# Scores by Exp, a sixth split down product, x2 ahead of the comparison, and two low parts on GpSimd

### What does this kernel compute?

```python
s = sigmoid(router_in @ W_router.T)
_, topk_idx = top_k(s + router_bias, 2)
s_sel = take_along_axis(s, topk_idx, axis=1)
gates = where(denom > 1e-9, s_sel / (denom + 1e-9), 1/2)   # denom = sum of s_sel
for e in range(8):
    h = gelu(x_flat @ r_w1[e].T)
    routed_out += h @ r_w2[e].T * gates_full[:, e:e+1]
out = (shared_out + routed_out) / 4                        # x2 = x1 + out
...
y = x @ W.T + fc_bias + z + b                              # z: low rank, x3 = x2 + gelu(y)
```

### Which lines change?

Five things are changed together. The scores of groups 1 to 7 are computed with Exp of the negated input, and VectorE makes 1 / (1 + score) of them; ScalarE then loads the table that holds Ln and Exp ahead of the scores and keeps it for the inverses, where it loaded the Sigmoid table and then this one. The down product of expert 1 becomes a sixth split product, with its high copy on ScalarE and its low part on GpSimd, beside that of expert 2. On TensorE the products of up 6, up 7, the low-rank, the shared and the route products come ahead of expert 1's down product, and no longer behind it. On VectorE x2 (residual2) is made ahead of the comparison and no longer after the count, the effective weights come first, and the low part of x (x_low) comes after the gates. The step that multiplied a mask of chosen experts is folded into scalar_tensor_tensor; hidden, a tile of its own, now shares x_decay's.

```diff
-MIDDLE = (2, 3, 4, 5, 6)
+MIDDLE = (1, 2, 3, 4, 5, 6)
...
+FIRST_STEPS = 12
+GATE_STEPS = 14
+KEPT_STEP = 7
...
             def scores(g):
...
-                nc.scalar.activation(score_rows[:], route_bank(g)[:, 0:S], ACT.Sigmoid, bias=route_cond[:, g:g + 1])\
-                    .then_inc(score_rows_ready, 1)
+                if g == 0:
+                    nc.scalar.activation(score_rows[:], FIRST_ROUTE[:, 0:S], ACT.Sigmoid, bias=route_cond[:, 0:1])\
+                        .then_inc(score_rows_ready, 1)
+                else:
+                    nc.scalar.activation(score_rows[:], ROUTE[:, 0:S], ACT.Exp, scale=-1.0, bias=minus_cond[:, g:g + 1])\
+                        .then_inc(score_rows_ready, 1)
...
                 if g >= 1 and nxt:
-                    load_table("natural_log_exp_and_others")
                     inverses(g + 1)
...
                 if nxt:
-                    load_table("sigmoid_and_others")
+                    load_table("natural_log_exp_and_others")
                     scores(g + 1)
...
-            def first_low(g):
-                k = E * g + MIDDLE[0]
-                pool.wait_ge(gated_hi_ready, NM * (g - 1) + 1)
+            def first_low(g, i):
+                k = E * g + MIDDLE[i]
+                pool.wait_ge(gated_hi_ready, NM * (g - 1) + i + 1)
...
                 split_x1(g + 1)
                 if g >= 1:
-                    first_low(g)
+                    first_low(g, 0)
+                    first_low(g, 1)
...
+            def sigmas(g):
                 link = gate_link(g, 0)
                 dve.wait_ge(score_ready, g + 1)
+                link(nc.vector.tensor_scalar(t8["risen"][:], sc, 1.0, None, ALU.add))
+                link(nc.vector.reciprocal(t8["sigma"][:], t8["risen"][:]))
...
-                link(nc.vector.tensor_scalar(t8["chosen"][:], t8["above"][:], 2.0, None, ALU.is_lt))
-                link(tt(t8["kept"][:], t8["chosen"][:], sc, ALU.mult))
+                link(nc.vector.scalar_tensor_tensor(t8["kept"][:], t8["above"][:], 2.0, score_of(g), ALU.is_lt, ALU.mult))
...
             def start(g):
                 nxt = g + 1 < GROUPS
-                if APART < g + 2 < GROUPS:
-                    x_low(g + 2)
+                effective(g)
                 turn_scores(g)
+                sigmas(g)
+                residual2(g - 1)
                 compare(g)
-                effective(g)
                 count(g)
-                residual2(g - 1)
                 shared(g, 0)
                 divisors(g)
                 shared(g, 1)
                 chosen_gates(g)
                 gates_out(g)
-                if g + 2 == APART:
-                    x_low(APART)
+                if APART <= g + 2 < GROUPS:
+                    x_low(g + 2)
                 if nxt:
                     normalize(g + 1)
...
                 expert(g, 4)
                 expert(g, 5)
-                gated_low(g, 1)
                 expert(g, 6)
                 gated_low(g, 2)
                 gated_low(g, 3)
                 expert(g, 7)
                 gated_low(g, 4)
+                gated_low(g, 5)
...
-                    if e == 2 and g >= 1:
+                    if e == 1 and g >= 1:
+                        up(g, 6)
                         up(g, 7)
                         if nxt:
                             lowrank(g + 1)
                             shared_up(g + 1, 0)
                             route(g + 1)
                     expert_down(g, e)
-                    if e + 5 < (E if g == 0 else E - 1):
+                    if e + 5 < (E if g == 0 else E - 2):
                         up(g, e + 5)
```

More of the change, by code:

```diff
@@ L35 @@
 SMALL = INDEX + 2
-GATE_STEPS = 13
-KEPT_STEP = 6
+FIRST_STEPS = 12
+GATE_STEPS = 14
+KEPT_STEP = 7
 SETUP_STEPS = 8
@@ L87, in build @@
         route_cond = sb("route_cond", [128, GROUPS])
+        minus_cond = sb("minus_cond", [128, GROUPS])
         x_all = sb("x_all", [128, B * S])
@@ L105, in build @@
         scaled_cum = sb("scaled_cum", [128, GB * PAD])
-        hidden = sb("hidden", [128, N])
+        hidden = x_decay
         x1 = [sb(f"x1_{p}", [128, N]) for p in range(2)]
@@ L112, in build @@
         score = sb("score", [128, S])
-        t8 = {n: sb(n, [128, GB, E]) for n in ("biased", "above", "chosen", "kept", "even", "gate_a")}
+        t8 = {n: sb(n, [128, GB, E]) for n in ("risen", "sigma", "biased", "above", "kept", "even", "gate_a")}
         t1 = {n: sb(n, [128, GB]) for n in ("denom", "empty2", "divisor", "inv_denom")}
-        pairs = {n: sb(n, [128, GB, E, E]) for n in ("lead", "beaten")}
+        lead = sb("lead", [128, GB, E, E])
+        beaten = lead
         gate_cols = sb("gate_cols", [128, S])
@@ L150, in cand_of @@
         def cand_of(g):
-            return hidden if g == 2 else inp_cand
+            return x3 if g == 2 else inp_cand
         def route_bank(g):
@@ L206, in build, with steps_behind @@
         block = ctx.enter_context(nc.Block())
+        def steps_behind(g):
+            return FIRST_STEPS + GATE_STEPS * (g - 1) if g else 0
         def side(h):
@@ L339, in scores @@
                 if g == 0:
-                    act.wait_ge(route_cond_ready, 1)
+                    act.wait_ge(route_cond_ready, 2)
                 else:
                     act.wait_ge(score_ready, g)
-                nc.scalar.activation(score_rows[:], route_bank(g)[:, 0:S], ACT.Sigmoid, bias=route_cond[:, g:g + 1])\
-                    .then_inc(score_rows_ready, 1)
+                if g == 0:
[4 more added lines that the diff above has]
+                        .then_inc(score_rows_ready, 1)
             def split_x1(g):
@@ L482, in new_infos @@
                 else:
-                    pool.wait_ge(gate_step, GATE_STEPS * (g - 1) + KEPT_STEP)
+                    pool.wait_ge(gate_step, steps_behind(g - 1) + KEPT_STEP)
                 nc.gpsimd.tensor_tensor(new_info[:], cand_of(g)[:], inv_sum[:], ALU.mult).then_inc(new_info_ready, 1)
@@ L511, in gate_total @@
                 nc.gpsimd.tensor_tensor(gate_sum[:], forget[g % 2][:], inp_of(g)[:], ALU.add).then_inc(gate_sum_ready, 1)
-            def first_low(g):
-                k = E * g + MIDDLE[0]
-                pool.wait_ge(gated_hi_ready, NM * (g - 1) + 1)
+            def first_low(g, i):
+                k = E * g + MIDDLE[i]
+                pool.wait_ge(gated_hi_ready, NM * (g - 1) + i + 1)
                 if g >= 2:
                     pool.wait_ge(down_mm, k - E + 1)
-                nc.gpsimd.tensor_tensor(gated_lo[0][:], h_gated[k % NH][:], gated_hi[0][:].bitcast(F32), ALU.subtract)\
+                nc.gpsimd.tensor_tensor(gated_lo[i][:], h_gated[k % NH][:], gated_hi[i][:].bitcast(F32), ALU.subtract)\
                     .then_inc(first_lo_ready, 1)
@@ L530, in _ @@
                 if g >= 1:
-                    first_low(g)
-            first_low(GROUPS - 1)
+                    first_low(g, 0)
+                    first_low(g, 1)
+            first_low(GROUPS - 1, 0)
+            first_low(GROUPS - 1, 1)
         @block.vector
@@ L649, in link, with score_of, compare @@
                     if wait:
-                        dve.wait_ge(gate_step, GATE_STEPS * g + done)
+                        dve.wait_ge(gate_step, steps_behind(g) + done)
                 return link
-            def compare(g):
+            def score_of(g):
+                return t8["sigma"][:] if g else sc
+            def sigmas(g):
                 link = gate_link(g, 0)
                 dve.wait_ge(score_ready, g + 1)
+                link(nc.vector.tensor_scalar(t8["risen"][:], sc, 1.0, None, ALU.add))
+                link(nc.vector.reciprocal(t8["sigma"][:], t8["risen"][:]))
+            def compare(g):
+                link = gate_link(g, 2 if g else 0)
                 if g == 0:
+                    dve.wait_ge(score_ready, 1)
                     dve.wait_ge(consts_loaded, 16)
-                link(tt(t8["biased"][:], sc, per_expert(route_bias), ALU.add))
+                link(tt(t8["biased"][:], score_of(g), per_expert(route_bias), ALU.add))
                 others = t8["biased"][:].unsqueeze(2).to_broadcast([128, GB, E, E])
                 own = t8["biased"][:].unsqueeze(3).to_broadcast([128, GB, E, E])
-                link(tt(pairs["lead"][:], others, own, ALU.subtract))
-                link(tt(pairs["beaten"][:], pairs["lead"][:], margin.unsqueeze(1).to_broadcast([128, GB, E, E]), ALU.is_ge))
+                link(tt(lead[:], others, own, ALU.subtract))
+                link(tt(beaten[:], lead[:], margin.unsqueeze(1).to_broadcast([128, GB, E, E]), ALU.is_ge))
             def count(g):
-                link = gate_link(g, 3)
-                link(nc.vector.tensor_reduce(t8["above"][:], pairs["beaten"][:], AX.X, ALU.add))
-                link(nc.vector.tensor_scalar(t8["chosen"][:], t8["above"][:], 2.0, None, ALU.is_lt))
-                link(tt(t8["kept"][:], t8["chosen"][:], sc, ALU.mult))
+                link = gate_link(g, 5 if g else 3)
```

(20 more changed lines are left out.)

### What did one profiled run look like?

The page is one execution under the profiler, slowest core; times in us unless marked ns, Lnnn a source line. Parts: engine busy times, 40 slices in busy tenths (PEclk is TensorE's granted clock), DMA queues, the critical chain, the costliest instruction groups (busy, mean ns, idle before and its releaser), DMA issues.

```text
span 219.3 us, 2999 instructions
## 1 busy us (share of the span) xinstructions
PE 211.3 (96%) x878; PEld 141.8 (65%) x878; DVE 183.5 (84%) x383; ACT 174.4 (80%) x298; POOL 54.2 (25%) x48
## 2 busy tenths in 40 slices
PE   8989999999989899999999999999999999999993
PEld 8646364476756667676766767676767856675662
DVE  3797989998899968988889878989789798992684
ACT  2898797938879689996899788996799848954872
POOL 1002063222540226222260225321270225100100
PEclk9999999999999999999999999999999999999999
DMA  6990092006300265002900146002920147004701
GB/s 190 354 312 4 20 318 86 1 10 248 140 0 0 84 185 205 3 0 95 357 22 3 55 145 275 0 3 90 288 94 3 51 135 289 0 3 140 304 27 69
DMA packets 10128, 25.27 MB, mean 115 GB/s; under 512 B 1408, under 2 KB 3456, under 8 KB 9984
## 3 DMA queue, kind: packets, MB, share of 16 engines
q1 hardware_dynamic: 9680, 24.81, 32.8%
q10 hardware_dynamic: 432, 0.27, 0.5%
HBM read 22.45 MB, written 2.62 MB: 114 GB/s over the span
## 4 chain that ended last, share of the span: by engine, by line
ACT 34%; PE 20%; DVE 15%; DMA 15%; issue 10%; POOL 3%; SPq 3%; DVEq 0%; POOLq 0%; ACTq 0%
ACT L286 11%; DMA gates<-gate_dram 8%; ACT gated_hi L380 7%; DMA gate_dram<-gate_T 5%; ACT bank L367 5%; DVE h_gated L705 3%; PE bank L1097 3%; PE bank L1048 3%; PE bank L935 3%; POOL x_decay L498 3%; PE bank L937 3%; PE bank L936 3%; ACT silu L356 2%; DMA small<-in_small 2%; ACT gate_sum L319 2%
## 5 line engine op out<-in xcount | busy, mean ns | idle before, releaser
L935 PE MATMUL bank<-x_hi,w_hi 128*128 128x512 f32 x105 | 54.5, 519 | 0.3 <-DVE w_lo L807 0.3
L286 ACT ACT_TABLE_LOAD x38 | 48.8, 1283 | 1.4 <-PEq L1227 0.7
L705 DVE TENSOR_TENSOR h_gated<-bank,gates 128x512 f32<-128x512 f32 x56 | 37.3, 682 | 6.4 <-DMA gates<-gate_dram 4.0
L936 PE MATMUL bank<-x_hi,w_lo 128*128 128x512 f32 x105 | 41.1, 392 | 0.0
L937 PE MATMUL bank<-x_lo,w_hi 128*128 128x512 f32 x105 | 41.1, 391 | 0.0
L367 ACT ACTIVATE bank<-bank 128x512 f32<-128x512 f32 x56 | 32.4, 582 | 10.0 <-PE bank L937 9.3
L1048 PE MATMUL bank<-h_shared,w_down 128*128 128x512 f32 x64 | 30.2, 596 | 0.3 <-DVE h_shared L695 0.2
L1097 PE MATMUL bank<-h_gated,w_down 128*128 128x512 f32 x58 | 29.5, 596 | 0.4 <-DVE h_gated L705 0.4
L935 PEld LDWEIGHTS bank<-x_hi,w_hi 128*128 128x128 f32 x105 | 19.7, 188 | 13.8 <-issue 8.7
L936 PEld LDWEIGHTS bank<-x_hi,w_lo 128*128 128x128 f32 x105 | 19.8, 188 | 10.2 <-issue 7.4
L695 DVE SCALAR_TENSOR_TENSOR h_shared<-silu,bank 128x512 f32<-128x512 f32 x32 | 21.6, 678 | 3.7 <-ACT silu L356 3.4
(11 more groups left out here) (159 smaller groups left out, 375.3 us busy)
## 6 DMA issues: line engine op xcount, KB each, us to landing
gates<-gate_dram SPq DMA_DIRECT2D x32, 512.0 KB, 5.4
out_T<-out_sb SPq DMA_DIRECT2D x7, 256.0 KB, 2.0
x_all<-in_xT SPq DMA_DIRECT2D x1, 1280.0 KB, 9.5
u_in<-in_uD SPq DMA_DIRECT2D x8, 128.0 KB, 3.1
x_all<-in_xT SPq DMA_DIRECT2D x3, 256.0 KB, 4.2
w_raw<-in_r1T SPq DMA_DIRECT2D x1, 512.0 KB, 5.7
w_down<-in_r2T SPq DMA_DIRECT2D x1, 512.0 KB, 7.6
gate_dram<-gate_T SPq DMA_DIRECT2D x8, 64.0 KB
```

What stands on the lines that cost most here:

```text
L286: nc.scalar.preload_act_table_set(name)
L705: tt(h_gated[k % NH][:], UP[e][:], gates[g % 2][:, e * N:(e + 1) * N], ALU.mult).then_inc(h_gated_ready, 1)
L935: nc.tensor.matmul(out, w_hi[:, w, :], hi, start=True, stop=False)
L936: nc.tensor.matmul(out, w_lo[:, w, :], hi, start=False, stop=False)
```

### What were the times without the change?

| | |
|---|---|
| Time, median of 3 runs | 221.77 us (221.04 to 222.25) |
| The profiled execution | 221.11 us, span 219.3 us, granted clock 1.0 |
| TensorE matmuls (PE) | busy 211.3 us, 96% of the span |
| VectorE (DVE) | 183.5 us, 84% |
| ScalarE (ACT) | 174.4 us, 80% |
| of it table loads (L286) | 38, of 1283 ns each |
| GpSimd (POOL) | 54.2 us, 25% |
| Gated high copies on ScalarE (L380) | 35, of 614 ns each |
| Gated low parts on GpSimd (L518) | 7, of 1375 ns each |
| Gated low parts on VectorE (L721) | 28, of 682 ns each |

### What was predicted before the run?

TensorE was taken to bound the steady groups; the split's 1.2 us would mostly go to new waits for x3. About zero in five groups, -0.3 us in the last two and -0.1 us in group 1 gave 221.4 us, range 219.5 to 223.5.

### Did it help?

The edit cost 3.7% of the run time.

The changed kernel takes 229.78 us (median of 4 runs, 229.55 to 230.16), against 221.42 us for the kernel before beside it: a ratio of 1.0369 with a 95% interval of 1.0336 to 1.0402. It is slower by 8.4 us, where 221.4 us and no clear change was forecast.

The account below looks back on a forecast made before the run.

Parts of the forecast that it names:

- TensorE bounds the steady groups: Steady groups of 25.0 us: TensorE's products follow without a gap; the split saves 0.17 us in each of seven groups.
- about 0.1 us is gained net: Group 1: the 1.1 us wait for x2 goes, but expert 1's 0.69 us now comes behind the x3 wait.
- -0.3 us in the last two: Last two groups: the split's saving of 0.17 us per group stays, -0.3 us, while five other groups come to about zero.
- The rival in the prediction: Six groups: the wait for x3 grows to 0.6 us each, 3.6 us, giving 224.2 us; chance of slower 0.26.

### Why was the prediction wrong?

**The outcome.** The change makes the kernel 8.4 us slower (221.4 to 229.8 us), and the main cause is the sixth split with the order of TensorE's work that it needs. With these and the second low part on GpSimd taken back, the time falls from 229.78 to 225.12 us, so they cost 4.7 us of the 8.4; put on top of the Exp scores alone, they cost 5.0 us (223.78 to 228.77 us). The largest piece stands in group 1, which takes 29.2 us with them and 26.8 us without. The Exp scores alone (with the folded mask and the shared tiles) cost 2.2 us, and VectorE's new order 1.3 us more.

**What was right.** The table loads fell from 38 to 32 and ScalarE's busy time by 3.6 us, and none of the variants is faster than the kernel before, so it was worth nothing to the time, as forecast. The low-rank products do come to wait for x3 in every steady group, by 0.29 us, which is the size that was forecast (0.1 to 0.3 us), and the wait for x2 in group 1 is gone.

**The step that failed first: "TensorE bounds the steady groups", carried over to the changed kernel.** The prediction took a group as TensorE's sum of work, less 0.17 us for the split, plus one new wait, that for x3, and got about zero. The groups grew by 0.55 us. Two terms were missing. TensorE waits another 0.22 to 0.27 us for the inputs of the shared experts' down products, which VectorE now makes behind the comparison; with x2 put back behind the count this wait is gone. And TensorE's step between split products is 0.233 us instead of 0.2305 us; over the 75 such products of a group that is 0.15 to 0.18 us, about what the split saves. So 0.29 + 0.27 + 0.15 - 0.17 = 0.54 us in one such group, and what else changed in TensorE's steps cancels to within 0.1 us. The step is as long with the scores alone (0.2326 us), so it isn't the split's. What lengthens it, placement of tiles or another thing, was not tried.

Behind both waits stands VectorE. TensorE was without gaps before, but VectorE's stream was nearly as long: in a steady group it idled 1.37 us ahead of the candidate (inp_cand, a step of the next group's recurrence), and 1.5 us in four shorter waits. The change gives VectorE two more steps for the scores, for which the prediction had no term (alone they put x2 off by 0.28 us in a steady group), moves the comparison behind x2 and its low parts behind more of the gelus, and lets one step stand 0.47 us beside a GpSimd operation, while TensorE comes sooner to what it needs from VectorE. From there a group is a circle through VectorE, as its stream and the waits read: last down product, x2, comparison, candidate, the next x1, x3, low-rank products, down products. With x2 first, the circle shows as the waits for x3 and the shared products; with x2 put back behind the count it shows as a wait for x2 of 0.28 us, and a steady group still takes 25.6 us. The prediction priced the one wait that it saw and not the lateness of the stream behind it.

**The step "about 0.1 us is gained net" in group 1.** It was 2.1 us lost. The prediction set the wait for x2 that goes (1.1 us) against expert 1's product, which now comes behind the wait for x3. That much held: the one wait went, and the other grew by 1.2 us, from 0.73 to 1.95 us. What it had no term for is the clock: behind the longer wait the granted clock fell from 1.00 to 0.50, and the low-rank products with the six products behind them took 3.77 us instead of 2.22 us, 1.55 us more. With the split and its order taken back and all else kept, the wait is 1.0 us, the mean granted clock of the span 1.00, and the group takes 26.8 us instead of 29.2. Nor did it have what makes group 1 differ in VectorE's stream: the low parts of the down weights are made there, once, in 1.74 us straight ahead of x3. That they make the wait long is read from the stream; no kernel was run with that step at another place.

**The step "-0.3 us in the last two" groups** (groups 6 and 7 were to keep what the split saves). Group 6 lost 1.5 us (25.1 instead of 23.6 us) and group 7 with the end 3.0 us. In group 6 TensorE waits 1.2 us for the shared products, 0.2 us before, and 0.4 us for x3. In group 7 the gates are on the path, since no recurrence of a next group stands between; the waits of the kernel before showed it (VectorE waits once, 4.0 us, for the gates), and the prediction didn't price it. The comparison behind x2 makes the gates 4.86 us behind x2 instead of 3.04 us, and the wait 5.83 us. With x2 put back behind the count alone, the wait is 3.7 us, group 7 with the end takes 25.8 us, and the kernel takes 227.12 us. The split adds to the end as well: with it on top of VectorE's order, group 7 and the end take 28.0 instead of 26.7 us, with a new wait of 1.1 us for a low part that VectorE now makes after expert 6.

**The rival in the prediction** (the wait for x3 grows to 0.6 us in each of six groups, 3.6 us, which gives 224.2 us) had the right sign. Its sum is close to the 3.5 us that were measured, but by luck: five of the waits were 0.28 to 0.41 us and one, in group 1, 1.95 us, and most of the loss lay elsewhere.

**Can the split be had without its order of TensorE's work?** Not with its low part where it is: with expert 1's product split and TensorE's order as before, the kernel took 249.52 us, since TensorE then waits 12.9 us in seven waits for the low part that stands third in GpSimd's queue. A low part made elsewhere was not tried.

**What stays open:** the longer step of the split products; how the cost of the split divides between the product itself, TensorE's order, GpSimd's second low part and the later low parts on VectorE; and what would be left if the low parts of the down weights, and the step that stands beside GpSimd, were moved. Each part was tried with the Exp scores in place; the split was not tried without them.

### What carries over to other kernels?

A gapless engine tells what bounded the kernel before, not what will bound it: when a change makes that engine faster or moves its work, look first at the idle time of the second engine in the same stretch, and follow the circle of waits through one whole period. Work that stands between an early producer and a late consumer covers a wait, so price a move by the wait it uncovers, and by the clock if that wait grows long. Look at the first and last periods by themselves: the first can hold steps that are done only once, and the last has less to cover a wait with. A saving that needs an operand from the end of a slow queue brings the new order with it, and both go on the bill.

### What did the runs show of the hardware?

A TensorE wait of 1.95 us, in a group where its only other wait was 0.12 us, was followed by a granted clock of 0.50 (1.2 GHz) from 64 to 67 us and 1.00 (2.4 GHz) from 68 us on. A wait of 1.64 us at the same place was not, in the profiles of two kernels, with x2 alone put back and with VectorE's whole order put back (1.00 from 60 to 69 us); nor was the wait of 1.0 us with the split taken back (mean granted clock of the span 1.00).

A VectorE step of 128x4 elements that takes 0.17 us took 0.64 us when it started at 101.96 us in the changed kernel, while a GpSimd operation ran from 101.28 to 102.58 us; it ended within 0.03 us of GpSimd's end. The same was so in each of groups 1 to 6 of the kernels with x2 ahead of the comparison, and in none of those with x2 behind the count, where the step starts no sooner than 0.01 us ahead of the operation's end.

VectorE's low part took 0.87 us, where 0.68 us is usual, when it started at 118.48 us in the changed kernel while GpSimd was in its second low part:

```profile
116.28 2.53 POOL L527 TENSOR_TENSOR gated_lo<-h_gated,gated_hi 128x512 fp32r<-128x512 f32 x2
118.48 0.87 DVE L740 TENSOR_TENSOR gated_lo<-h_gated,gated_hi 128x512 fp32r<-128x512 f32 x1
```

GpSimd's ended at 118.81 us, so VectorE's was 0.19 us longer with 0.33 us of GpSimd's left when it started. The Trainium skill, SBUF — State Buffer, "SBUF: two separate sides", says that a VectorE operation with two SBUF inputs and a GpSimd operation that reads SBUF share a port pair, which the one that starts first holds for its whole instruction. The trace agrees with that rule in that VectorE was held up; its operation is longer by 0.19 us and not by the whole 0.33 us.

The table loads took 1283 ns on average before and after, 38 and 32 of them. The Trainium skill, ScalarE activation tables: per-element evaluation and per-set limits, "What a function is on this engine", gives 1283 ns between functions of two sets and no switch within one; by that rule, the trace agrees, as the scores' Exp (120.74 us) and the Ln of the inverses (121.01 us) ran behind one load (119.44 us) in the changed kernel.
